# First loads and engine orders of an adjacency block on 8 cores

## The diff under test

The load of `first` moves from SyncE's queue, where it stood between the two graphs of pair a, to ScalarE's queue, behind the bias rows. GpSimd's list is reordered: `ones(a)` before `bias_rows`, `conv_parameters` from the start to behind `low_weights(1)`, `low_weights(0)` behind the second layernorm of pair b, `zero_edges(a)` early. The lists of ScalarE, VectorE and TensorE are reordered too; no call is added or dropped. Stretches of ScalarE's and VectorE's lists that only shift calls of layers 2 and 3 against each other are left out below.

```diff
--- before.py
+++ after.py
@@ -243,9 +243,6 @@
             def load_x_adjt(p, g):
                 sp.dma_start(p.x_adjt[:, g, :], x_adj_t_d[p.k][:, g, :]).then_inc(sem(f"x_adjt_in{g}_{p.k}"), 16)
 
-            def load_first():
-                sp.dma_start(first[:, :], vec_w0).then_inc(sem("first_in"), 16)
-
             def load_adj(p):
                 sp.dma_start(p.adj[:, :, :], adj_d[p.k]).then_inc(sem(f"adj_in_{p.k}"), 16)
 
@@ -268,7 +265,6 @@
 
 
             load_x_adjt(a, 0)
-            load_first()
             load_x_adjt(a, 1)
             load_x_adjt(b, 0)
             load_x_adjt(b, 1)
@@ -415,29 +411,29 @@
 
 
             constants()
+            ones(a)
             bias_rows()
-            ones(a)
             layer_parameters()
-            conv_parameters()
             rsqrt(0, a, 0)
             ones(b)
             rsqrt(0, a, 1)
             rsqrt(0, b, 0)
+            zero_edges(a)
             rsqrt(0, b, 1)
             rsqrt(1, a, 0)
             rsqrt(1, a, 1)
             sum_taps(0, 4)
             sum_taps(4, 8)
-            low_weights(0)
             rsqrt(1, b, 0)
             rsqrt(1, b, 1)
+            low_weights(0)
             low_weights(1)
+            conv_parameters()
             low_weights(2)
             low_weights(3)
             rsqrt(2, a, 0)
             low_weights(4)
             rsqrt(2, a, 1)
-            zero_edges(a)
             low_weights(5)
             low_weights(6)
             low_weights(7)
@@ -445,14 +441,14 @@
             low_weights(8)
             low_weights(9)
             rsqrt(2, b, 1)
+            zero_edges(b)
             multiply_factors(a, "right")
-            zero_edges(b)
+            low_weights(10)
             multiply_factors(a, "left")
-            low_weights(10)
             multiply_factors(b, "right")
             low_weights(11)
+            low_weights(12)
             multiply_factors(b, "left")
-            low_weights(12)
             old_share(a, 0, 2)
             old_share(a, 2, 4)
             rsqrt3(a, 0, 2)
@@ -472,6 +468,9 @@
 
                 act.dma_start(bias_raw[:, :, :], bias_rows_d.broadcast_to([BIAS_PARTS, len(BIAS_ROWS), P]))\
                     .then_inc(sem("bias_in"), 16)
+
+            def load_first():
+                act.dma_start(first[:, :], vec_w0).then_inc(sem("first_in"), 16)
 
             def copy_u0(p, g):
                 act.wait_ge(sem("u0_ps"), 2 * p.k + g + 1)
@@ -634,6 +633,7 @@
 
 
             load_bias()
+            load_first()
             copy_u0(a, 0)
             positive_part(a, 0)
             copy_u0(a, 1)
@@ -647,9 +647,8 @@
             positive_part(b, 1)
             copy_u1(a, 1)
             hidden(a, 0)
+            hidden(a, 1)
             norm0(b)
-            hidden(a, 1)
-            high_weights(0)
             copy_u1(b, 0)
             copy_u1(b, 1)
             hidden(b, 0)
@@ -657,35 +656,36 @@
             hidden(b, 1)
             copy_x2t(a, 0)
             copy_x2t(a, 1)
+            high_weights(0)
+            high_weights(1)
             copy_q(a, 0)
-            high_weights(1)
             high_weights(2)
+            norm1(b)
             copy_q(a, 1)
-            norm1(b)
             high_weights(3)
+            copy_x2t(b, 0)
             negate_max(a, 0)
             exponentials(a, 0)
             exponentials(a, 1)
...
             gate_tanh(b, 2, 3)
             new_state(b, 0, 2)
+            gate_tanh(b, 3, 4)
             new_state(b, 2, 3)
-            gate_tanh(b, 3, 4)
             norm3(a, 0, 2)
+            norm3(a, 2, 4)
             new_state(b, 3, 4)
-            norm3(a, 2, 4)
             norm3(b, 0, 2)
             norm3(b, 2, 3)
 
@@ -1057,19 +1057,19 @@
             weigh_scores(a, 0)
             norm1(b)
             weigh_scores(a, 1)
+            mask_adjacency(b)
             invert_sums(a, 0)
-            mask_adjacency(b)
+            weigh_scores(b, 0)
             residual2(a, 0)
+            statistics2(a, 0)
             invert_sums(a, 1)
-            statistics2(a, 0)
-            weigh_scores(b, 0)
             residual2(a, 1)
             statistics2(a, 1)
+            invert_sums(b, 0)
             weigh_scores(b, 1)
-            invert_sums(b, 0)
             norm2(a)
...
             reset_state(a, 2, 4)
             before_new(a, 2, 4)
-            statistics3(a, 0, 2)
             new_share(a, 2, 4)
             mix(a, 2, 4)
             statistics3(a, 2, 4)
             reset_state(b, 0, 2)
             before_new(b, 0, 2)
             reset_state(b, 2, 3)
+            new_share(b, 0, 2)
+            mix(b, 0, 2)
             before_new(b, 2, 3)
-            new_share(b, 0, 2)
+            statistics3(b, 0, 2)
+            reset_state(b, 3, 4)
+            before_new(b, 3, 4)
             new_share(b, 2, 3)
-            mix(b, 0, 2)
-            reset_state(b, 3, 4)
-            statistics3(b, 0, 2)
             mix(b, 2, 3)
-            before_new(b, 3, 4)
+            new_share(b, 3, 4)
             statistics3(b, 2, 3)
-            new_share(b, 3, 4)
             mix(b, 3, 4)
             statistics3(b, 3, 4)
             norm3(b, 3, 4)
@@ -1409,10 +1409,10 @@
             layer0_bias(a, 0)
             spread_gate_bias()
             layer0_channels(a, 0)
+            layer0_nodes(a, 1)
             layer0_bias(a, 1)
+            layer0_channels(a, 1)
             layer0_bias(b, 0)
-            layer0_nodes(a, 1)
-            layer0_channels(a, 1)
             layer0_nodes(b, 0)
             warm_up(3)
             layer0_channels(b, 0)
@@ -1420,40 +1420,40 @@
             layer1_nodes(a, 0)
             layer0_bias(b, 1)
             layer0_channels(b, 1)
+            layer1_bias(a, 0)
             layer1_nodes(a, 1)
             layer1_hidden(a, 0)
-            layer1_bias(a, 0)
+            layer1_hidden(a, 1)
             layer1_bias(a, 1)
-            layer1_hidden(a, 1)
             layer1_out(a, 0)
+            layer1_out(a, 1)
             layer1_nodes(b, 0)
-            layer1_out(a, 1)
             layer1_nodes(b, 1)
             layer1_hidden(b, 0)
             layer1_hidden(b, 1)
             layer1_bias(b, 0)
             layer1_out(b, 0)
+            layer1_bias(b, 1)
             turn_x2(a, 0)
-            layer1_bias(b, 1)
             turn_x2(a, 1)
             layer1_out(b, 1)
             queries(a, 0)
             score_masks(a, 0)
...
@@ -1469,57 +1469,57 @@
             turn_x3(b, 0)
             conv_shared(a, 2, 5)
             conv_shared(a, 5, 7)
+            conv1(b, 0)
             conv_even(a, 0, 2)
+            turn_x3(b, 1)
+            conv_even(a, 2, 5)
+            conv1(b, 1)
+            conv_even(a, 5, 7)
+            conv_even(a, 7, 9)
             conv_shared(a, 7, 9)
-            conv_even(a, 2, 5)
-            conv_even(a, 5, 7)
-            turn_x3(b, 1)
-            conv_even(a, 7, 9)
-            conv1(b, 0)
+            space(b)
+            conv_shared(b, 0, 2)
+            conv_even(b, 0, 2)
             conv_odd(a, 0, 2)
-            conv1(b, 1)
+            distances(a, 0)
+            distances(a, 1)
+            messages(b)
             conv_odd(a, 2, 4)
+            conv_shared(b, 2, 5)
+            conv_shared(b, 5, 7)
             conv_odd(a, 4, 6)
+            conv_even(b, 2, 5)
+            message_sums(a, 0)
             conv_odd(a, 6, 8)
-            space(b)
-            messages(b)
-            conv_even(b, 0, 2)
-            distances(a, 0)
-            conv_even(b, 2, 5)
+            message_sums(a, 1)
+            conv_shared(b, 7, 9)
             conv_even(b, 5, 7)
-            conv_shared(b, 0, 2)
-            distances(a, 1)
+            gate_state(a, 1)
+            distances(b, 0)
+            gate_state(a, 2)
             conv_even(b, 7, 9)
-            message_sums(a, 0)
-            conv_shared(b, 2, 5)
-            message_sums(a, 1)
-            conv_shared(b, 5, 7)
             conv_odd(b, 0, 2)
-            conv_shared(b, 7, 9)
+            gate_messages(a, 1)
+            gate_state(a, 0)
             conv_odd(b, 2, 4)
-            conv_odd(b, 4, 6)
-            distances(b, 0)
-            gate_state(a, 1)
-            gate_state(a, 0)
-            gate_messages(a, 1)
             gate_messages(a, 0)
             distances(b, 1)
             gate_conv(a, 0)
             gate_conv(a, 1)
+            conv_odd(b, 4, 6)
             conv_odd(b, 6, 8)
-            gate_state(a, 2)
+            gate_state(a, 3)
             message_sums(b, 0)
+            gate_messages(a, 3)
             gate_messages(a, 2)
-            gate_state(a, 3)
+            message_sums(b, 1)
             gate_conv(a, 2)
-            message_sums(b, 1)
-            gate_messages(a, 3)
             gate_conv(a, 3)
-            gate_state(b, 1)
             gate_state(b, 0)
-            gate_messages(b, 1)
             gate_messages(b, 0)
             gate_conv(b, 0)
+            gate_state(b, 1)
+            gate_messages(b, 1)
```

(97 more changed lines are left out.)

## The program it belongs to

```python
# layer 0: graph convolution with PReLU
out = einsum('bnm,bme->bne', adj, x @ W) + bias;  out = where(out >= 0, out, prelu_a * out)
# layer 1: graph isomorphism network
h = relu(((1 + eps) * x + adj @ x) @ W1 + b1);  out = h @ W2 + b2
# layer 2: attention, scores weighed by adj
s = einsum('bsd,btd->bst', x @ W, x) * adj;  s = where(mask, s, -1e30);  out = softmax(s) @ x
# layer 3: convolution over nodes (17 taps), distance-weighed messages, gated state
h = relu(bn1(conv1d(x, conv1_w, 1 tap)));  x_conv = relu(bn2(conv1d(h, conv2_w, 17 taps)) + x)
s = x @ w_se.T + b_se;  A = exp(-squared_distances(s)) * adj
x_nmp = A @ relu(x @ w_msg.T + b_msg)
gi = concat(x_conv, x_nmp) @ w_ih.T + b_ih;  gh = x @ w_hh.T + b_hh
r, z = sigmoid(gi_r + gh_r), sigmoid(gi_z + gh_z);  n = tanh(gi_n + r * gh_n)
out = (1 - z) * n + z * x
```

## Where the time went without the edit

| | before |
|---|---|
| median of 3 runs | 93.54 us (93.5 to 93.81) |
| the profiled execution | 93.83 us, its span on the slowest core 92.0 us |
| spans of the 8 cores | 90.5 to 92.0 us, granted clock 0.966 to 0.981 |
| TensorE busy | 80.3 us (87%) |
| VectorE busy | 63.6 us (69%) |
| ScalarE busy | 56.9 us (62%) |
| GpSimd busy | 56.7 us (62%) |
| chain that ended last | PE 57%, GpSimd 19%, DMA 8%, ScalarE 6%, VectorE 3% |
| DMA | 6.08 MB, nearly all in the first 22 us |

### Its profile

How to read it: one execution, slowest core, us unless ns; L and a number is a source line. 1 busy time by engine, 2 the same in 40 slices (tenths; PEclk the granted TensorE clock), 3 DMA queues, 4 the chain that set the end, 5 groups by cost and what they waited for, 6 DMA issues and landing times.

```text
span 92.0 us, 1602 instructions; the slowest of 8 cores (90.5 to 92.0 us)
## 1 busy us (share of the span) xinstructions
PE 80.3 (87%) x523; PEld 73.1 (79%) x523; DVE 63.6 (69%) x198; ACT 56.9 (62%) x138; POOL 56.7 (62%) x103
## 2 busy tenths in 40 slices
PE   3997799999999699999999999999999999994000
PEld 3975598899886499499999999999999999992000
DVE  0752799988386798797919559089842495989930
ACT  4112565582857999999894746696650475547450
POOL 6698193754898954899677820907220420989970
PEclk9999999999999999999999999999999999999755
DMA  1999999992000000000000000000000000000113
GB/s 20 261 198 259 267 328 302 326 308 110 4 0 0 7 0 0 0 7 0 0 0 0 0 7 0 0 0 0 0 0 7 0 0 0 4 0 0 57 57 114
DMA packets 2460, 6.08 MB, mean 66 GB/s; under 512 B 274, under 2 KB 1042, under 8 KB 2324
## 3 DMA queue, kind: packets, MB, share of 16 engines
q1 hardware_dynamic: 2448, 5.98, 21.9%
q10 hardware_dynamic: 4, 0.01, 0.1%
HBM read 5.46 MB, written 0.52 MB: 65 GB/s over the span
## 4 chain that ended last, share of the span: by engine, by line
PE 57%; POOL 19%; DMA 8%; ACT 6%; DVE 3%; issue 3%; SPq 1%; POOLq 1%
PE bank L1340 21%; DMA x_adjt<-in_x_adj_t 8%; PE bank L1380 7%; PE bank L1165 4%; PE bank L1285 3%; POOL rstd L383 3%; PE bank L1187 3%; POOL room L395 3%; POOL rstd L367 3%; POOL w_raw L406 3%; POOL room L398 3%; PE bank L1216 2%; PE bank L1316 2%; PE bank L1226 2%; PE bank L1202 2%
## 5 line engine op out<-in xcount | busy, mean ns | idle before, releaser
L1340 PE MATMUL bank<-conv_h,w_hi 128*128 128x256 f32 x52 | 15.5, 298 | 0.0
L1340 PE MATMUL bank<-conv_h,w_lo 128*128 128x256 f32 x52 | 14.7, 283 | 0.0
L1340 PE MATMUL bank<-conv_l,w_hi 128*128 128x256 f32 x52 | 14.7, 282 | 0.0
L353 POOL TENSOR_TENSOR w_lo<-w_raw,w_hi 128x384 fp32r<-128x384 f32 (+1 forms) x13 | 12.9, 1004 | 2.7 <-ACT w_hi L633 2.7
L414 POOL TENSOR_TENSOR room<-room 96x512 f32<-96x512 f32 x4 | 5.9, 1475 | 7.8 <-ACT room L561 7.8
L1340 PEld LDWEIGHTS bank<-conv_h,w_hi 128*128 128x128 f32 x52 | 9.9, 190 | 0.1
L1340 PEld LDWEIGHTS bank<-conv_h,w_lo 128*128 128x128 f32 x52 | 9.8, 189 | 0.1
L1340 PEld LDWEIGHTS bank<-conv_l,w_hi 128*128 128x128 f32 x52 | 9.8, 189 | 0.0
L367 POOL TENSOR_TENSOR rstd<-var_eps,minus_half 128x2 f32<-128x2 f32 x12 | 9.3, 778 | 0.5
L395 POOL TENSOR_SCALAR room<-room 128x256 f32<-128x256 f32 (+1 forms) x5 | 3.7, 733 | 9.2 <-ACT room L611 9.1
L361 POOL TENSOR_SCALAR var_eps<-stats 128x2 f32<-128x2 f32 x12 | 3.1, 258 | 8.2 <-DVE stats L819 7.8
(11 more groups left out here) (154 smaller groups left out, 258.8 us busy)
## 6 DMA issues: line engine op xcount, KB each, us to landing
x_adjt<-in_x_adj_t SPq DMA_DIRECT2D x4, 384.0 KB, 7.3
w_raw<-in_w_split SPq DMA_DIRECT2D x1, 1280.0 KB, 13.4
adj<-in_adj SPq DMA_DIRECT2D x2, 512.0 KB, 13.4
w_raw<-in_w_split SPq DMA_DIRECT2D x1, 576.0 KB, 16.1
mask<-in_mask SPq DMA_DIRECT2D x2, 256.0 KB, 12.1
out_x<-room SPq DMA_DIRECT2D x3, 128.0 KB, 1.7
w_all<-in_w_full SPq DMA_DIRECT2D x1, 320.0 KB, 8.3
out_x<-room SPq DMA_DIRECT2D x2, 64.0 KB, 1.6
```

Source lines behind the costliest of these rows:

```text
L353: pool.tensor_tensor(w_lo[:, lo * P:hi * P], w_raw[:, lo * P:hi * P], w_hi[:, lo * P:hi * P].bitcast(F32), ALU.subtract).then_inc(sem("w_p ...
L1340: op = pe.matmul(out.rearrange("p (g n) -> p g n", g=2), block_of(wp, w), part[which][:, :, k:k + half], start=(at == 0 and n == 0 and gro ...
```

## Expected

TensorE's total work was taken to bound 31 to 77 us, with loads and GpSimd before it and GpSimd after: 93.54 - 0.4 - 0.5 + 0.1 + 0.1 = 92.84, about 92.8 us, 8 times in 10 between 91.7 and 93.9.

## Measured

Slower: a run takes 1.2% more time than it did.

The changed kernel takes 94.84 us (94.41 to 95.01, 4 runs) against 93.68 us (93.5 to 94.22) of the kernel before on the same chip: a ratio of 1.0119, with a 95% interval of 1.0064 to 1.0173. It is slower by 1.1 to 1.2 us; 92.8 us was forecast.

What follows compares the result with a forecast made beforehand.

Steps and rivals of the forecast that it cites:

- the net gain of 0.4 us at the start: Before layer 1: second graph lands sooner, TensorE's bias rows give back about 0.2 us, vectors later, parameters gone from GpSimd: -0.4 us.
- The load of the second graph: Pair a's second graph, issued 0.42 us earlier without 75 KB ahead in its queue, lands 0.4 to 0.8 us sooner.
- The middle: Low weight behind pair b's second layernorm cuts TensorE's 0.71 us idle, winning 0.5 us; parameters among low weights lose 0.1 us.
- The end: From 77.5 us GpSimd sets the end, its order kept; VectorE takes the last row's statistics later: 0.1 us lost.
- The strongest way to a slower kernel: Moved parameters delay low weights and third layernorm 1 us, TensorE stalls at even taps, tail adds: 94.2 us; slower by over 0.3%: 0.22.

## Review

### Why the prediction was wrong

The main cause of the slowdown is the late landing of one load, which holds the vectors (PReLU slope, eps, batch-norm columns) and the first weight. Moved to ScalarE's queue behind the bias rows, that load of 75 KB shares the DMA engines (98 to 99% busy from 4 to 8 us on the slowest core) with four loads of 384 KB that SyncE issues from 0.73 us on, and lands 5.1 to 6.9 us after its issue at 1.26 us, where it took 2.9 to 3.9 us when it stood second in SyncE's queue. With this load moved alone and every list as before the kernel took 94.95 us (ratio 1.0133); with it put back and every list as changed, 93.82 us (ratio 1.0015). With the load third on SyncE's queue, behind both graphs of pair a, it took 94.43 us (ratio 1.0068), so standing behind them is enough for a loss; whether ScalarE's queue adds to it was not settled.

**The step that failed** is the net gain of 0.4 us at the start. The prediction said that the vectors come later but that the batch-norm parameters are gone from GpSimd there, and gave the lateness no price. The parameters gave nothing back: before, GpSimd idled 1.22 us behind them on core 1 until VectorE's statistics came. Before, two loads stood ahead of the first layernorm: from the landing of the second graph it is 5.0 us to layer 1 (core 1: 8.03 to 13.04 us), from that of the vectors 6.74 us, by way of GpSimd's `self_diag` (the scaled identity, 1.26 us), VectorE's `adj_diag` (its addition to the adjacency's diagonal, 0.9 us), the residual and the layernorm. The second figure is read in the changed kernel, where it is 6.74 or 6.75 us on seven of the eight cores; that sameness is what shows that the vectors set the begin of layer 1 on all of them. Before, they landed at 4.62 us on core 1; with 6.74 us behind them that makes 11.4 us, and 12.2 us with the 0.8 us that `self_diag` took longer in that kernel (2.09 us to `adj_diag`): 0.9 to 1.7 us to spare. They came 2.5 us later, at 7.15 us, so layer 1 begins at 13.89 us instead of 13.04. The median core lost 0.73 us, where 0.4 us of gain was forecast.

**The load of the second graph, forecast to land 0.4 to 0.8 us sooner:** its aggregation starts at 7.71 us on core 1, not 7.98, and on no core of the changed kernel did TensorE wait for it. How much sooner it landed can't be read, as TensorE reached it only behind the product that needs the late weight. It bought nothing, since the vectors had become the later of the two.

**The slowest core lost more by TensorE.** There the vectors landed at 8.15 us, TensorE waited 1.9 us, its clock fell (below), and layer 1 began at 15.16 us, against 13.88 on the slowest core before. The metric takes the slowest of eight cores, and the landing of the vectors spreads from 6.40 to 8.15 us.

**The middle, -0.5 us for the low weight and +0.1 us for the parameters.** GpSimd's first low weight of layer 3 now comes behind pair b's second layernorm and no longer ahead of it. The mechanism was right and its size was off: with this alone moved in the kernel before, TensorE's wait for pair b's norm fell from 0.7 to 0.2 us on seven of eight cores, but the stretch from layer 1 to the end got shorter by 0.3 us only, all of it ahead of conv1 (the time, 93.5 us, ratio 0.998 with 0.9925 to 1.0035, can't confirm that). In the changed kernel even this isn't to be seen before conv1: that stretch is 0.26 us longer, so the rest of the new lists lost about 0.6 us there, if the two simply add (which of their moves did it was not tried), and the convolution and gates gave 0.26 us back. The parameters among the low weights cost nothing that shows: TensorE did not wait for low weights. Forecast -0.4 us for the middle, measured 0.0 us.

**The end, +0.1 us.** It is 0.06 us shorter. The traces bear out that GpSimd sets it: on the slowest core VectorE's last row waits 1.16 us for GpSimd's `rstd` in the changed kernel and waited 1.42 us before.

**The strongest way to a slower kernel** was looked for in the moved parameters, the low weights and the tail, with 94.2 us. The kernel was slower, and not for that reason: the late vectors should have been this rival. The distance from their landing to layer 1 can be added up from the timeline of before.

The Trainium skill has the rule that would have warned. Its page "DMA: Bandwidth & Descriptors", section "Issuing engines are not separate DMA queues", says that loads started by different engines run on the same 16 DMA engines and interleave with each other. The traces agree: on ScalarE's queue the vectors took 5.1 to 6.9 us, third on SyncE's queue 4.1 to 5.6 us, and second there 2.9 to 3.9 us.

### What to carry to other kernels

When a small load is moved behind large ones, follow every consumer of it to the first point where two loads meet, and compare landing time plus remaining work for each: here 4.6 + 6.7 us (7.5 with GpSimd as slow as it was there) against 8.0 + 5.0 us, so the small load had 0.9 to 1.7 us to spare and was made 2.5 us later. The second issuing queue let SyncE issue the second graph 0.42 us earlier and gave the small load no place ahead; of the three places compared, only the one ahead of the second graph on SyncE's queue kept the time of before (93.82 us, against 94.43 and 94.84). And an idle time of TensorE that goes away can be worth less than its length: 0.5 us less waiting for pair b's norm shortened the rest by 0.3 us.

### What the runs showed of the hardware

A load of 9 KB and one of 75 KB, issued on ScalarE's queue at 0.72 and 1.26 us beside large ones on SyncE's, fared very differently: over the eight cores the bias rows landed at 2.6 to 3.2 us, the vectors at 6.4 to 8.15 us. With the vectors issued first of the two, in the one execution traced (95.17 us), they landed after 3.6 to 3.9 us on four cores and after 5.0 to 5.5 us on the other four, where the first graph was late as well (4.8 to 5.3 us, against 3.4 to 3.7). How the DMA engines divide their time between the two queues was not settled.

A wait for data can cost the clock too. The slowest core of the changed kernel, windows of 2 us: stretch, length, busy time of PE, PEld, DVE, ACT, POOL, granted clock, DMA share, GB/s:

```profile
4.00:6.00 2.00, 2.00 (x11) 1.57 (x9) 1.47 (x2) 0.24 (x1) 0.47 (x1) 1.00 0.99 194
6.00:8.00 2.00, 0.24 (x2) 0.00 (x0) 0.00 (x0) 0.14 (x1) 0.00 (x0) 1.00 0.98 254
8.00:10.00 2.00, 1.83 (x6) 1.69 (x7) 0.74 (x4) 0.38 (x1) 1.08 (x2) 0.52 0.85 260
10.00:12.00 2.00, 1.74 (x7) 1.10 (x6) 1.90 (x8) 0.86 (x2) 0.00 (x0) 0.62 0.58 86
```

TensorE was busy for 0.24 us of the stretch from 6 to 8 us, waiting for the vectors; in the two stretches behind it the granted clock was 0.52 and 0.62 (the lower of its two levels, 1.2 GHz, is 0.50), and then 1.00 again. From the landing of the vectors to layer 1 this core needed 7.01 us, the others 6.74, so 0.27 us went there: TensorE came to layer 1 late with its other products and did not wait for the layernorm, as it did for 0.5 to 0.9 us on the others. With the first residual moved ahead of `adj_diag` the slowest core showed the same: a wait of 1.82 us, then 0.53 and 0.61. Core 7 of the changed kernel was busy for 0.42 us from 6 to 8 us, waited 1.6 us for the vectors, and kept a clock of 1.00, so such a wait may or may not cost the clock.
